# Value banks at a tile's turn, and the steps at which expert weights are split

## The diff under test

Of the groups of the fourth tile, group 13 goes to bank 3 of `psS` and group 15 to bank 1 of `psT` (before: bank 1 of `psS` and `psO`); groups 12 and 14 stay in `psO`. The waits that guard these banks change with them, and only group 13's low half is still evicted in the same step as its high half. The experts' gate weights are loaded at unit 80 (before 110) and split at steps 98 and 102 (before 115 and 116); the up weights are loaded at unit 105 (before 115) and split at 115 and 118 (before 121 and 122); the shared weights are split at 122 (before 124), the down weights at 129 (before 126). For that the staging buffer and the split weights lie in other slots of the query region, and the splits wait for the scores of the tile that owned the slot.

```diff
-        wgu_f = slot(6, 7).rearrange("p (k n) -> p k n", k=KE)
+        wgu_f = slot(4, 5).rearrange("p (k n) -> p k n", k=KE)
...
-        wgu = slot(4, 6).bitcast(BF16).rearrange("p (w m k n) -> p w m k n", w=2, m=2, k=KE)
-        wsh = slot(6, 7)[:, 0:1024].bitcast(BF16).rearrange("p (w k n) -> p w k n", w=2, k=KE)
-        wdn = slot(6, 7)[:, 1024:1792].bitcast(BF16).rearrange("p (w k n) -> p w k n", w=2, k=3)
+        wgu = slot(5, 7).bitcast(BF16).rearrange("p (m w k n) -> p w m k n", w=2, m=2, k=KE)
+        wsh = slot(4, 5)[:, 0:1024].bitcast(BF16).rearrange("p (w k n) -> p w k n", w=2, k=KE)
+        wdn = slot(7, 8)[:, 0:768].bitcast(BF16).rearrange("p (w k n) -> p w k n", w=2, k=3)
...
         def pv_bank(G):
 
             if G % 2 and G <= GT - 3:
-                return psS[:, 1, :]
-            return psT[:, 1, :] if G > GT and G % 2 else psO[:, :]
+                return psS[:, 3 if G == GT - 3 else 1, :]
+            return psT[:, 1, :] if G % 2 else psO[:, :]
...
         def pv_before(G):
 
-            if G % 2:
-                return G - 2 if G <= GT - 3 or G > GT + 1 else G - 1 if G < GT else -1
-            return G - 1 if G == GT else G - 2
+            return G - 2 if G not in (GT - 3, GT - 1) else -1
...
-        WSPLIT = [(NT - 1) * HQ + n_ for n_ in (3, 4, 9, 10, 12, 14)]
+        WSPLIT = [(NT - 2) * HQ + n_ for n_ in (2, 6, 19, 22, 26)] + [NU + 1]
...
-                if u == 7 * HQ - 2:
-                    sp.wait_ge(scores, 7 * HQ)
+                if u == 5 * HQ:
+                    sp.wait_ge(scores, 5 * HQ)
                     sp.dma_start(wgu_f, d["wg"].rearrange("(k p) n -> p k n", p=P)).then_inc(loaded["wgu"], 16)
-                if u == WSPLIT[1] - 1:
+                if u == WSPLIT[1] + 3:
                     sp.wait_ge(w_lo, 2)
                     sp.dma_start(wgu_f, d["wu"].rearrange("(k p) n -> p k n", p=P)).then_inc(loaded["wgu"], 16)
...
+            weights_low(5)
             tree_sum(0)
             rstd_of(2 * NT - 1)
...
                     act.wait_ge(loaded["wgu"], 16 * (m + 1))
+                    act.wait_ge(scores, (NT - 2 + m) * HQ)
                     s.activation(wgu[:, 0, m, k, :], wgu_f[:, k, :], ACT.Copy).then_inc(w_hi, 1)
...
                     act.wait_ge(loaded["wdn"], 32)
+                    act.wait_ge(scores, NU)
                     s.activation(wdn[:, 0, 0, :], wdn_f[:, 0, :], ACT.Copy).then_inc(w_hi, 1)
...
-                if G is not None and lag == (0 if G // NG == TURN - 1 else 1):
+                if G is not None and lag == (0 if G == GT - 3 else 1):
                     dve.wait_ge(oT_hi, G + 1)
...
                     if u == UT:
+                        pe.wait_ge(oT_lo, GT - 4)
+                    if u == UT + 1:
                         pe.wait_ge(oT_lo, GT - 2)
-                    if u == UT + 1:
-                        pe.wait_ge(var_ready, NSPREAD + 1)
...
-                        if G == GT + 1:
-                            pe.wait_ge(pT_lo, chunk_end[UT - 1])
+                        if G == GT - 3:
+                            pe.wait_ge(var_ready, NSPREAD + 1)
                         if pv_before(G) >= 0:
                             pe.wait_ge(oT_lo, pv_before(G) + 1)
```

## The computation

```python
# layer 0: 16 query heads of 128, 4 key/value groups, causal, 1024 tokens
h = _layernorm(x) * (1 + ca) + sa
scores = jnp.where(causal, einsum('bgqtd,bgksd->bgqts', q, k) / sqrt(128), -inf)
probs = jax.nn.softmax(scores, axis=-1)
out = einsum('bgqts,bgksd->btgqd', probs, v)
x = x + ga * (out.reshape(b, t, 2048) @ wo)
h = _layernorm(x) * (1 + cb) + sb
probs = softmax(xt @ w_router)                       # 128 virtual experts, top 4
basis = silu(xt @ w_gate) * (xt @ w_up)              # w_gate, w_up: 256 x 1024
mixed = einsum('tek,tki->tei', mix_sel, basis)
out = einsum('teh,te->th', mixed @ w_down, coeff)
out = out + silu(xt @ shared_w_gate) * (xt @ shared_w_up) @ shared_w_down
x = x + gb * out
# layer 1: full attention of 16 heads of 16, then 8 experts of 176 (top 2) and a shared one
```

## The kernel as it stood

| | before |
|---|---|
| time, median of 3 runs | 739.44 us (738.55 to 739.81) |
| profiled execution: time, span | 741.46 us, 739.7 us |
| mean granted TensorE clock | 0.907 |
| TensorE matmul busy | 585.9 us (79%) |
| VectorE busy | 509.7 us (69%) |
| ScalarE busy | 371.5 us (50%) |
| GpSimd busy | 191.3 us (26%) |
| the chain that ended last | PE 44%, DVE 27%, ACT 9%, issue 7%, POOL 4%, DMA 4% |

### Profiler output for the unedited kernel

The page is one execution under the profiler, slowest core; times in us unless marked ns, Lnnn a source line. Parts: engine busy times, 40 slices in busy tenths (PEclk is TensorE's granted clock), DMA queues, the critical chain, the costliest instruction groups (busy, mean ns, idle before and its releaser), DMA issues.

```text
span 739.7 us, 12006 instructions
## 1 busy us (share of the span) xinstructions
PE 585.9 (79%) x4251; PEld 374.7 (51%) x4296; DVE 509.7 (69%) x1154; ACT 371.5 (50%) x775; POOL 191.3 (26%) x191
## 2 busy tenths in 40 slices
PE   3866996888897888989989678859763746679997
PEld 1322443656554545545444356647633534557775
DVE  5766776778878699998998723464875525556664
ACT  2443434756767578778887622353333110564342
POOL 3033776434543000000031302242541200430000
PEclk9999997999999899999999999978975655789999
DMA  8400010000001577978999755400177770000000
GB/s 317 188 1 0 29 32 8 1 2 1 2 1 50 108 123 141 172 129 157 178 245 172 128 135 162 204 0 2 48 186 157 99 85 1 1 0 8 15 9 29
DMA packets 173276, 61.53 MB, mean 83 GB/s; under 512 B 161264, under 2 KB 168736, under 8 KB 172448
## 3 DMA queue, kind: packets, MB, share of 16 engines
q1 hardware_dynamic: 164768, 60.22, 36.6%
q10 hardware_dynamic: 8448, 0.53, 0.9%
HBM read 29.27 MB, written 4.19 MB: 45 GB/s over the span
## 4 chain that ended last, share of the span: by engine, by line
PE 44%; DVE 27%; ACT 9%; issue 7%; POOL 4%; DMA 4%; SPq 3%; DVEq 0%; ACTq 0%
PE psS L1453 24%; PE psO L1453 6%; PE psM L1453 5%; PE psT L1453 4%; DVE q_region L1128 2%; POOL q_region L581 2%; PE psT L1569 2%; PE psT L1870 1%; DVE negmax L1111 1%; DMA pt_region<-q_region 1%; DVE wkv_region L1146 1%; ACT wq_region L777 1%; SPq L520 1%; DVE xn L953 1%; DMA packed_heads<-v_region 1%
## 5 line engine op out<-in xcount | busy, mean ns | idle before, releaser
L1453 PE MATMUL psS<-k_region,q_region 128*128 128x512 bf16 (+5 forms) x889 | 170.1, 327 | 17.1 <-POOL q_region L581 5.3
L1453 PEld LDWEIGHTS psS<-k_region,q_region 128*128 128x128 bf16 x896 | 87.5, 102 | 71.3 <-issue 14.5
L777 ACT ACTIVATE wq_region<-psS,negmax 128x128 f32<-128x128 f32 (+7 forms) x128 | 94.9, 741 | 49.6 <-DVE negmax L1111 49.0
L1111 DVE TENSOR_REDUCE negmax<-psS 128x1 f32<-128x128 f32 (+7 forms) x128 | 96.6, 754 | 23.9 <-PE psS L1453 21.7
L1128 DVE SCALAR_TENSOR_TENSOR q_region<-wq_region,rinv,q_region 128x640 bf16<-128x640 f32 (+3 forms) x64 | 70.6, 1105 | 5.4 <-ACT q_region L787 5.2
L1453 PE MATMUL psS<-q_region 128*128 128x256 bf16 (+1 forms) x672 | 65.3, 252 | 2.4 <-issue 2.4
L787 ACT ACTIVATE q_region<-wq_region,rinv 128x640 bf16<-128x640 f32 (+3 forms) x64 | 62.8, 984 | 3.3 <-DMA pt_region<-q_region 3.3
L1453 PE MATMUL psO<-pt_region,v_region 128*128 128x512 bf16 x211 | 57.7, 384 | 5.3 <-DVE wkv_region L1146 4.7
L1453 PEld LDWEIGHTS psS<-q_region 128*128 128x128 bf16 x672 | 54.3, 101 | 10.7 <-issue 2.6
L618 POOL TENSOR_TENSOR wq_region<-wq_region,rinv 128x128 f32<-128x128 f32 (+3 forms) x64 | 46.1, 722 | 49.4 <-DVE rinv L1121 49.4
L588 POOL TENSOR_TENSOR rstd<-ve,mhalf 128x1 f32<-128x1 f32 x16 | 10.6, 666 | 158.3 <-DVE ve L1093 158.3
(11 more groups left out here) (244 smaller groups left out, 1128.7 us busy)
## 6 DMA issues: line engine op xcount, KB each, us to landing
q_region<-in_zeros SPq DMA_DIRECT2D x2, 2048.0 KB, 8.2
pt_region<-in_zeros SPq DMA_DIRECT2D x2, 2048.0 KB, 10.5
q_region<-in_wq SPq DMA_DIRECT2D x1, 2048.0 KB, 12.6
pt_region<-in_wo SPq DMA_DIRECT2D x4, 512.0 KB, 10.4
k_region<-in_w SPq DMA_DIRECT2D x2, 792.0 KB, 5.9
pt_region<-in_wmod SPq DMA_DIRECT2D x1, 1536.0 KB, 15.8
packed_heads<-wq_region SPq DMA_DIRECT2D x2, 768.0 KB, 3.9
q_region<-packed_heads SPq DMA_DIRECT2D x48, 32.0 KB, 2.5
```

The costliest lines, as they stand in the source:

```text
L777: s.activation(probs[:, u % 4, 0:w], psS[:, 2 * (u % 2):2 * (u % 2) + 2, :] .rearrange("p a n -> p (a n)")[:, 0:w], ACT.Exp, bias=negmax[: ...
L1111: v.tensor_reduce(negmax[:, u % 4:u % 4 + 1], psS[:, 2 * (u % 2):2 * (u % 2) + 2, :] .rearrange("p a n -> p (a n)")[:, 0:w], AX.X, ALU.max ...
L1453: return te.matmul(out_, lhsT=lhsT, rhs=rhs, start=start, stop=stop)
```

## Measured

Run time went down by 0.73%.

| | before | after |
|---|---|---|
| time, median (runs) | 738.71 us (6) | 733.54 us (6; 730.82 to 735.16) |
| ratio after to before, 95% interval | | 0.9927 [0.9903, 0.9951] |
| profiled execution: time, span | 741.46, 739.7 us | 735.16, 733.4 us |
| mean granted TensorE clock | 0.907 | 0.918 |

A forecast was written before the change was run, and what follows sets the result against it. The prediction saw TensorE waiting for VectorE's evictions at the fourth-to-fifth-tile passage and ScalarE waiting for GpSimd in the eighth tile. Gains of 4 + 5 = 9 us took 739.4 to about 730.4 us, range 725.5 to 735.0 us.

The forecast's parts named there:

- The passage from the fourth to the fifth tile: Fourth to fifth query tile: new banks end TensorE's 2.1 and 4.7 us waits for VectorE's evictions; 4 us counted.
- The reserve: Same passage: only 4 of 6.8 us of waits counted, because VectorE's own steps bound that stretch closely.
- the sum: Whole kernel: 4 us from the passage plus about 5 us from the eighth tile, 9 us faster.
- The eighth tile: ScalarE's wait for GpSimd's up-weight subtractions (5.16 us) falls away; down weights' split (0.52 us) moves behind the last exponential.
- The charge of 1 us for the moved copies: Seventh tile: two more gate copies, partly hidden behind TensorE, cost 1 us; about 5 us of the weights' gain stay.
- the sentence on how the time might come out slower: Tiles 4 to 7: group 13's new wait and earlier loads and copies stall 9 us, VectorE bounds; about 742 us; slower 0.07.

## Review

### Why the forecast came out too large

The forecast said 730.4 us, 9 us faster, with a range of 725.5 to 735.0 us. The kernel took 733.54 us against 738.71 us, ratio 0.9927 [0.9903, 0.9951]. Side and range were right. **The measured gain is that of the value banks: with them alone the kernel took 733.78 us, with the weights' half alone 739.64 us against 739.72 us before. The weights' half gains 5.9 us in the eighth tile and loses 6.1 us on the way there, mainly because its two loads of 1 MB now hold up the DMA transposes of the probabilities.**

A unit is one head of one tile of 128 queries (128 units in all), and its lead is the time by which its exponential on ScalarE starts earlier than in the kernel before.

- *The passage from the fourth to the fifth tile: 4 us of the 6.8 us of waits, the rest kept back for VectorE's own steps.* This step was right, for the waits. TensorE's stretch on the chain behind them starts 4.67 us earlier, 0.65 us of which were there before the change acts, so 4.0 us. The reserve was needed: TensorE still waits 1.6 and 1.0 us for other steps of VectorE there. But the lead rose from 0.65 to 6.44 us, so 5.8 us, and the other 1.8 us are a term that the sum did not have: TensorE's clock. Before, TensorE idled 4.66 us for the eviction, and its granted clock was 0.51 from 240.3 to 247.2 us; after, it was 1.00, and the same stretch of matmuls took 14.90 us instead of 16.66 us. The lower clock is there in both kernels with the old banks and in none of the four with the new ones. With the banks changed alone, the lead of unit 85 was still there at unit 116 (7.36 us each time).
- *The eighth tile: about 5 us of ScalarE waiting for GpSimd, and 0.5 us of the down weights' split.* Right. With only the up and shared weights' splits put back to their old steps, a wait of 6.5 us was back and the kernel took 738.49 us, 4.95 us more than the whole change. Of the 5.9 us that the eighth tile gave, about 4 us are gone with it.
- *The charge of 1 us for the moved copies.* For the copies it was about right: 0.84 us are lost behind the first gate split, in each of the four kernels that have it there. This is still where the sum failed, since the charge was the only one and left the loads out; they appeared only in the sentence on how the time might come out slower. Between units 85 and 116 the kernel lost 6.3 us. With the loads cut to a sixteenth of their bytes, every instruction kept, it lost 2.1 us there, so the bytes cost at least 4.1 us. By the units at which the lead falls, the gate load cost 4.1 us (2.9 us at the late transpose, and 1.2 us more behind it, with the granted clock at 0.50 for 3.4 us) and the up load 1.3 us.
- *The total.* 5.8 us won, 6.3 us lost and 5.9 us won make 5.4 us, close to the 5.2 us of the medians. That the time still fell into the range is in part luck: the clock's 1.8 us, which nobody had counted, paid for a third of the loads.
- *Why the same loads were cheap before.* They were issued at 367.38 and 383.85 us, among the eighth tile's first units. With the banks alone, where they stayed at their units, the lead was 7.33 to 7.37 us at units 111 to 116 and 6.89 us from unit 117 on, so they cost about 0.5 us there although one transpose took 8.87 us from its issue to its landing. The DMA engines were not less busy there: in the nine us behind the gate load at its old place their share was 1.16 at 217 GB/s in the kernel before (367.4 to 376.4 us), against 1.11 at the new place. In the kernel before, units 114 to 118 start 3.1 to 4.5 us apart, with the router of an earlier tile in these steps; units 84 to 88, which the early gate load meets, start 1.9 to 3.0 us apart. A transpose that comes some us late is noticed only where the buffer is asked for sooner. That the spacing is the reason was read from the traces and not tried by a run of its own.
- *How the delay reaches the path.* After the change the load is issued at 281.11 us, and four transposes are issued in the 10.6 us behind it. In the nine us behind the issue, 282 to 291 us, the DMA engines' share was 1.11 at 252 GB/s (the share adds up the packets' times, which overlap, so it can pass 1). In the kernel before, the nine us with the same transposes and no load (287.4 to 296.4 us) had 0.92 at 172 GB/s. The load lands after 6.5 us, the transpose that ScalarE needs comes 3.47 us late, and that unit's normalizing, its subtraction on VectorE and TensorE's next scores (2.3 us of wait) follow it. From 274.91 to 279.62 us, just ahead, the queue issued nothing; whether the load would have been cheaper there was not tried.

The Trainium skill, page "DMA: Bandwidth & Descriptors", section "Queues, rings and completion order", says that SyncE owns one row of rings, one on each of the 16 DMA engines, and that descriptors are consumed in ring order there. The trace agrees: the transpose issued right behind the load, at 282.09 us, is the one that comes 3.47 us late. The same page, section "Issuing engines are not separate DMA queues", says that DMAs issued from other engines run on the same 16 DMA engines and interleave; by that, issuing the load from ScalarE would still compete for them. No run here shows that.

Open: with the small loads the kernel took 725.29 us, about 4 us less than its attention accounts for. Its granted clock behind the attention was 0.84, where the others had 0.82 or 0.83; why, and what of it is due to the other weights' values, was not tried. What sets off the lower clock is open too: behind the gate split TensorE waited 2.0 us after the whole change and the clock stayed up, and with the small loads it waited 2.05 us at the same place and the clock fell.

### What to carry to other kernels

Moving a load earlier takes it out of one place and puts its bytes into another: look at the new place too, not only at the wait that goes away at the old one, and there at how soon each buffer is asked for again (here the likely reason for the two prices, not a tried one). The DMA share alone would not have told the price here: it was as high behind the gate load at its old place (1.16), where the loads cost 0.5 us, as at the new one (1.11), where that load cost 4.1 us. Price a moved load as a term of the sum, as one prices a moved instruction. Where TensorE waits, read the granted clock behind the wait too, because the matmuls that follow may run at the lower level: that was 1.8 us of the 5.8 us won and 1.2 us of the 6.3 us lost. When a change has two halves, follow one repeated event (here the exponential of each unit) through both traces: a net gain can hide a gain, a loss and a second gain of about 6 us each, which the final difference does not show.

### What the runs showed of the hardware that was not expected

The DMA transposes alone kept the DMA engines busy to a share of 0.61 in 257 to 282 us, at only 115 GB/s, and to 0.92 at 172 GB/s in the nine us of the kernel before in which the changed kernel has its gate load too. There was therefore less room beside them than the bandwidth suggests: a load of 1 MB took 6.5 us to land and delayed a transpose by 3.47 us, and one of 64 KB, issued in the same place, took 2.7 us and left a wait of 0.17 us there.

A wait of TensorE can cost more than its length. Behind the 4.66 us wait at the old passage the granted clock was 0.51 for 6.9 us, and the same matmuls took 1.8 us longer than at 1.00; behind the 2.27 us wait at the gate load it was 0.50 for 3.4 us. Behind a wait of 2.0 us elsewhere it stayed at 1.00.
